# Graph layer with 34 periods of 47 edge tiles in place of 32 periods of 50: a blind prediction and its test

### What is the reference?

```python
# x: (12500, 128) nodes; src, dst: 212500 edges, sorted by dst
h = relu(layernorm(x))
msg = relu(h[src] @ W1a.T) @ W1b.T
sums = segment_sum(msg, dst, 12500)
cnt = segment_sum(ones, dst, 12500)
agg = layer_norm(sums / max(cnt, 1), ln1_g, ln1_b)
fx = layer_norm(h + (h - agg) * w, ln2_g, ln2_b)
out = x + relu(concat([fx, agg]) @ W2a.T) @ W2b.T
```

### Which lines change?

A period has six chunks of 6, 5, 6, 5, 6 and 5 gathered tiles in place of six of six. It therefore has 33 ticks and 47 tiles, 14 of them dense as before. 34 periods fit instead of 32, and 27 gathered tiles are left for the end instead of 25. Of the 1661 tiles 476 are dense instead of 448 and 1185 gathered or raw instead of 1213; the raw ones are 64 as before (`RAWS` now says so), so that the last two periods have none. The rest of the diff makes the places of chunks and halves follow from the list of sizes, takes the counting products at the start chunk by chunk, and keeps two node tiles of one lane 15 ticks apart.

```diff
--- before.py
+++ after.py
@@ -25,16 +25,19 @@
 DWIN = 12
 DCOL = 128
 STRIDE = 136
-CH = 6
-NCH = 6
+CHS = (6, 5) * 3
+CH = max(CHS)
+NCH = len(CHS)
 NPRE = 6
-RAWS = 71
+RAWS = 64
 
 NSEL = 6
 WIN = 64
-PER = DN + CH * NCH
-TICKS = CH * NCH
-HALF = TICKS // 2
+TICKS = sum(CHS)
+PER = DN + TICKS
+
+CAT = tuple(sum(CHS[:c]) for c in range(NCH))
+HALF = CAT[NCH // 2]
 WIDTH = 704
 ROW = 386
 
@@ -69,11 +72,23 @@
         if s < NPRE:
             return s * CH
         if s < NM:
-            return PRE + (s - NPRE) // NCH * PER + DN + (s - NPRE) % NCH * CH
+            return PRE + (s - NPRE) // NCH * PER + DN + CAT[(s - NPRE) % NCH]
         return PRE + NP * PER + (s - NM) * CH
 
     def chunk_tiles(s):
-        return min(CH, ET - chunk_first(s))
+        return CHS[(s - NPRE) % NCH] if NPRE <= s < NM else min(CH, ET - chunk_first(s))
+
+
+    def chunk_tick(s):
+        return sum(chunk_tiles(i) for i in range(s))
+
+    chunk_at = {chunk_tick(s) + k: (s, k) for s in range(NS) for k in range(chunk_tiles(s))}
+
+
+    def raw_at(p):
+        r, o = divmod(p - PRE, TICKS)
+        g, o = (2 * r, o) if o < HALF else (2 * r + 1, o - HALF)
+        return (g, o) if 0 <= g < NRAW else (0, -1)
 
     def chunk_period(s):
         return max(s - NPRE, 0) // NCH
@@ -84,10 +99,10 @@
 
     def raw_of(s, k):
         g, last = divmod(s - NPRE, NCH // 2)
-        return g if last == NCH // 2 - 1 and k == CH - 1 and 0 <= g < NRAW else None
+        return g if last == NCH // 2 - 1 and k == chunk_tiles(s) - 1 and 0 <= g < NRAW else None
 
     def raw_tile(g):
-        return PRE + g // 2 * PER + DN + CH * (NCH // 2) * (g % 2 + 1) - 1
+        return PRE + g // 2 * PER + DN + (TICKS if g % 2 else HALF) - 1
 
 
     fills, filled = {}, {}
@@ -128,6 +143,8 @@
         assert len(fresh) <= 4, (r, len(fresh))
         for i, t in enumerate(fresh):
             start[t] = begins(r + 1) + 5 + i * (9 if len(fresh) > 2 else 14)
+            if t > 1:
+                start[t] = max(start[t], start[t - 2] + 15)
     T_LAST = begins(NP)
     free = [start[t] + 15 for t in range(done[NP - 1] - 2, done[NP - 1])]
     free = dict(zip((done[NP - 1] % 2, 1 - done[NP - 1] % 2), free)) | {2: T_LAST, 3: T_LAST}
@@ -596,7 +613,10 @@
             pe.wait_ge(dst_set, 1)
             by_period = key[0:1, PRE:PRE + NP * PER].rearrange("p (r k) -> p r k", k=PER)
             nc.tensor.matmul(ps[:, 6, 0:ND], ones[0:1, :], by_period[:, :, 0:DN], start=True, stop=True)
-            nc.tensor.matmul(ps[:, 5, 0:NP * NCH], ones[0:1, :], by_period[:, :, DN:PER:CH], start=True, stop=True)
+            by_chunk = ps[:, 5, 0:NP * NCH].rearrange("p (r c) -> p r c", c=NCH)
+            for c in range(NCH):
+                nc.tensor.matmul(by_chunk[:, :, c:c + 1], ones[0:1, :], by_period[:, :, DN + CAT[c]:DN + CAT[c] + 1],
+                                 start=True, stop=True)
             nc.tensor.matmul(ps[:, 4, 0:NPRE], ones[0:1, :], key[0:1, 0:PRE:CH], start=True, stop=True)
             nc.tensor.matmul(ps[:, 4, NPRE:NPRE + NS - NM], ones[0:1, :], key[0:1, PRE + NP * PER:ET:CH],
                              start=True, stop=True).then_inc(base_sent, 1)
@@ -700,7 +720,7 @@
             with pe.If(flag == 0):
                 for p in range(TICKS_ALL):
                     if p < END:
-                        s, k = p // CH, p % CH
+                        s, k = chunk_at[p]
                         if k == 0:
                             begin_chunk(s)
                         add_tile(s, k)
@@ -725,10 +745,10 @@
                             hidden(t, q)
                         if o == 13:
                             project(t, q)
-                    g, o = divmod(p - PRE, HALF)
-                    if 0 <= g < NRAW and o == 6:
+                    g, o = raw_at(p)
+                    if o == 6:
                         turn_raw(g)
-                    if 0 <= g < NRAW and o == 8:
+                    if o == 8:
                         multiply_raw(g)
                     for b in build_at.get(p, ()):
                         build(b)
@@ -907,7 +927,7 @@
                 act.wait_ge(e_made, g + 1)
                 if s >= 4:
                     act.wait_ge(chunk_used, s - 3)
-                nc.scalar.activation(gat[:, s % 4, (CH - 1) * D:CH * D], pEr, ACT.Relu).then_inc(e_msg, 1)
+                nc.scalar.activation(gat[:, s % 4, (chunk_tiles(s) - 1) * D:chunk_tiles(s) * D], pEr, ACT.Relu).then_inc(e_msg, 1)
 
             act.wait_ge(m_r, NB)
             nc.scalar.activation(blocks[:, 0:4 * BATCH * D], ones[:, 0:1].broadcast_to([P, 4 * BATCH * D]),
@@ -944,14 +964,14 @@
                             scale_fx(*at)
                         if o == 12:
                             relu_hidden(*at)
-                    g, o = divmod(p - PRE, HALF)
-                    if 0 <= g < NRAW and o == 3:
+                    g, o = raw_at(p)
+                    if o == 3:
                         raw_std(g)
-                    if 0 <= g < NRAW and o == 5:
+                    if o == 5:
                         raw_h(g)
-                    if 0 <= g < NRAW and o == 7:
+                    if o == 7:
                         raw_keep(g)
-                    if 0 <= g < NRAW and o == 9:
+                    if o == 9:
                         raw_relu(g)
                     if p in convert_at:
                         b = convert_at[p]
@@ -1028,9 +1048,9 @@
                 dve.wait_ge(dst_set, 1)
                 nc.vector.tensor_tensor(by_period[:, :, 0:DN], by_period[:, :, 0:DN], dense_b, ALU.subtract)
                 for c in range(NCH):
-                    a = DN + c * CH
-                    nc.vector.tensor_tensor(by_period[:, :, a:a + CH], by_period[:, :, a:a + CH],
-                                            chunk_b[:, :, c:c + 1].broadcast_to([P, NP, CH]), ALU.subtract)
+                    a, n = DN + CAT[c], CHS[c]
+                    nc.vector.tensor_tensor(by_period[:, :, a:a + n], by_period[:, :, a:a + n],
+                                            chunk_b[:, :, c:c + 1].broadcast_to([P, NP, n]), ALU.subtract)
                 for s in (*range(NPRE), *range(NM, NS)):
                     tiles, at = key[:, chunk_first(s):chunk_first(s) + chunk_tiles(s)], base_at(s)
                     nc.vector.tensor_scalar(tiles, tiles, base_b[:, at:at + 1], None, ALU.subtract)
@@ -1315,8 +1335,9 @@
 
                 for p in range(-1, TICKS_ALL):
                     if p >= 0:
-                        if p % CH == 0 and 0 < p // CH < NS:
-                            add_chunk(p // CH - 1)
+                        s, k = chunk_at.get(p, (0, -1))
+                        if k == 0 and s:
+                            add_chunk(s - 1)
                         if p == END:
                             add_chunk(NS - 1)
                         for r in range(NP):
@@ -1339,15 +1360,16 @@
                                 mix_norm(*at)
                             if o == 14:
                                 residual(*at)
-                        g, o = divmod(p - PRE, HALF)
-                        if 0 <= g < NRAW and o == 2:
+                        g, o = raw_at(p)
+                        if o == 2:
                             raw_stats(g)
-                        if 0 <= g < NRAW and o == 4:
+                        if o == 4:
                             raw_scale(g)
-                        if p % CH == 1 and p // CH + 2 < NS:
-                            ready_hot(p // CH + 2)
-                        if p % CH == 2 and p // CH + 2 < NS:
-                            ready_counts(p // CH + 2)
+                        s, k = chunk_at.get(p, (0, -1))
+                        if k == 1 and s + 2 < NS:
+                            ready_hot(s + 2)
+                        if k == 2 and s + 2 < NS:
+                            ready_counts(s + 2)
                     if p == PRE - 1:
                         dve.wait_ge(c_low, NB)
                         nc.vector.memset(blocks[:, RB:NT * STRIDE // 2], 0.0).then_inc(rest_zero, 1)
```

### What does the profiler show before the change?

One profiled execution on the slowest core, in us unless ns is written; L12 is line 12 of the kernel. 1 busy time (PEld: TensorE's weight loads), 2 busy tenths in 40 slices (PEclk: granted clock), 3 DMA queues, 4 the chain that ended last, 5 costly groups with the idle time before them and its releaser, 6 DMA issues.

```text
span 1580.8 us, 34765 instructions
## 1 busy us (share of the span) xinstructions
PE 1404.2 (89%) x9535; PEld 1055.2 (67%) x9535; DVE 1186.1 (75%) x4400; ACT 982.7 (62%) x2443; POOL 1190.6 (75%) x1223
## 2 busy tenths in 40 slices
PE   3634999999999999999999999999999999999987
PEld 3523777766766766677767667766777767667766
DVE  5789778777777877787777777777777777777754
ACT  4936666666666666666666666666666666666632
POOL 7778777777777777777777777777777777777774
PEclk8965999999999999999999999999999999999995
DMA  8821122222222222222222222222222222222221
GB/s 219 225 80 39 49 60 66 60 63 63 59 63 63 63 63 60 60 63 61 61 64 63 60 63 63 63 63 60 63 63 61 63 63 61 61 63 63 63 66 42
DMA packets 98756, 109.43 MB, mean 69 GB/s; under 512 B 25158, under 2 KB 79162, under 8 KB 98570
## 3 DMA queue, kind: packets, MB, share of 16 engines
q0 software_dynamic: 38816, 79.57, 19.4%
q1 hardware_dynamic: 59754, 27.67, 6.3%
HBM read 94.33 MB, written 12.82 MB: 68 GB/s over the span
## 4 chain that ended last, share of the span: by engine, by line
POOL 67%; issue 22%; DVE 6%; PE 3%; ACT 1%; DMA 1%; DVEq 0%; SPq 0%; POOLq 0%; ACTq 0%
POOL gh L510 67%; PE ps L581 1%; DVE blocks L1142 1%; DVE mem L1181 1%; DVE mem L1177 1%; DVE st L1113 0%; PE ps L572 0%; DVE ones_hot L1194 0%; DMA gh<-in_src_dram 0%; PE ps L555 0%; DVE hot_sum L1207 0%; DMA gh<-messages,idx 0%; DVE gh L1201 0%; ACT mem L831 0%; ACT blocks L781 0%
## 5 line engine op out<-in xcount | busy, mean ns | idle before, releaser
L510 POOL DMA_INDIRECT gh<-messages,idx x1149 | 1126.1, 980 | 351.8 <-issue 349.3
L853 ACT CAST blocks<-ps 128x396 f32 (+1 forms) x1344 | 679.3, 507 | 426.5 <-PE ps L676 369.3
L687 PE MATMUL ps<-mem,blocks 128*128 128x385 bf16 x3136 | 693.5, 327 | 0.0
L665 PEld LDWEIGHTS ps<-gh 128*128 128x128 f32 x2426 | 410.8, 195 | 195.1 <-DMA gh<-messages,idx 150.2
L665 PE MATMUL ps<-gh 128*128 128x64 f32 x2426 | 450.4, 269 | 60.6 <-DMA gh<-messages,idx 53.4
L676 PE MATMUL ps<-ones_hot 128*128 128x396 bf16 (+1 forms) x1344 | 422.5, 333 | 38.5 <-ACT blocks L853 23.6
L1194 DVE TENSOR_SCALAR ones_hot<-iota_r,key 128x396 bf16<-128x396 f16 (+1 forms) x1344 | 414.9, 334 | 1.5 <-PE ps L676 1.3
L687 PEld LDWEIGHTS ps<-mem,blocks 128*128 128x128 bf16 x3136 | 305.8, 98 | 148.1
L1215 DVE TENSOR_TENSOR nodes<-nodes,ps 128x128 f32 x203 | 58.3, 287 | 198.3 <-PE ps L665 187.8
L676 PEld LDWEIGHTS ps<-ones_hot 128*128 128x128 bf16 x1344 | 161.0, 120 | 63.1 <-DVE ones_hot L1194 43.3
L1207 DVE TENSOR_REDUCE hot_sum<-gh 128x64 f32<-128x384 f32 x203 | 161.8, 797 | 0.2
(11 more groups left out here) (199 smaller groups left out, 1569.9 us busy)
## 6 DMA issues: line engine op xcount, KB each, us to landing
gh<-messages,idx POOLq DMA_INDIRECT x1149, 2.5
nodes<-in_x_dram SPq DMA_DIRECT2D x95, 64.0 KB
out_dram<-nodes SPq DMA_DIRECT2D x95, 64.0 KB
mem<-in_x_dram SPq DMA_DIRECT2D x13, 448.0 KB
messages<-mem SPq DMA_DIRECT2D x12, 448.0 KB, 4.0
messages<-blocks SPq DMA_DIRECT2D x2, 448.0 KB, 3.1
mem<-in_x_dram,idx POOLq DMA_INDIRECT x54
gh<-in_src_dram SPq DMA_DIRECT2D x1, 768.0 KB
```

Of the source, the lines that this page charges most:

```text
L510: return nc.gpsimd.indirect_dma_start(out=gat[:, s % 4, k * D:(k + 1) * D], out_offset=None, in_=table, in_offset=bass.IndirectOffsetOnAxi ...
L665: last = nc.tensor.matmul(psS[s % 2], gat[:, s % 4, k * D:(k + 1) * D], hot[:, s % 4, k, :], start=k == 0, stop=k == n - 1)
L687: last = nc.tensor.matmul(psD, A[:, hi, 0:DCOL], parts[:, hi, 0:3 * D + 1], start=hi == 0, stop=hi == NT - 1)
L853: nc.scalar.copy(A[:, hi0:hi1, ds(at, DWIN)], psA[b % 2][:, 0:n].rearrange("p (i c) -> p i c", c=DWIN)).then_inc(taken, 1)
```

### How fast was the old version?

| | |
|---|---|
| median of three runs | 1585.29 us |
| profiled execution, its own time | 1582.63 us |
| span of the profile | 1580.8 us, 34765 instructions |
| PE busy | 1404.2 us (89%) |
| weight loads (PEld) busy | 1055.2 us (67%) |
| DVE busy | 1186.1 us (75%) |
| ACT busy | 982.7 us (62%) |
| POOL busy | 1190.6 us (75%) |
| mean granted TensorE clock | 0.961 of full speed |

### What did the forecast say?

The prediction took GpSimd's stream of gathers as the limit for most of the time: 1585.3 us less 36 us for 28 gathers is 1549 us, plus 5 us allowed for TensorE falling behind, 1554 us, between 1545 and 1579 us.

### Faster or slower?

Faster: a run takes 1.7% less time than it did.

The changed kernel takes 1556.13 us (median; 1555.46 to 1558.27) against 1584.76 us before on the same chip: ratio 0.9827, 95% interval 0.9813 to 0.9842. That is 28.6 us faster; the forecast was 1554 us. The profiled execution took 1556.29 us, with a span of 1554.5 us.

What follows compares the result with a forecast made beforehand.

Steps and rivals of the forecast that it cites:

- The sum: Whole kernel: 28 fewer gathers at 1.286 us on GpSimd save 36 us, from 1585.3 to 1549 us.
- Can TensorE follow?: TensorE per period: some 279 records, 38.5 us at 138 ns, against GpSimd's 39.9 us; it probably just keeps up.
- The strongest other side: Periods with TensorE as limit, no denser: 34 of 42.3 us, ending about 1611 us; slower by over 0.2%: chance 0.11.
- The allowance of 5 us: Periods in which TensorE falls behind GpSimd: 5 us added to 1549 us, giving 1554 us.

### Why was the prediction right?

**The main cause.** The kernel became 28.6 us faster because GpSimd issues 28 gathers fewer, 1121 instead of 1149, on the stream that sets its time. Shown from both sides: the old kernel with 28 fetches left out, and nothing else changed, took 1550.78 us instead of 1585.11 us; the changed kernel with 28 fetches more (raw tiles made ordinary ones) took 1594.49 us instead of 1556.13 us.

**The sum.** The prediction took 28 x 1.286 = 36 us, with 1.286 us as busy time and issue of one gather. The two runs measured 34.3 and 38.4 us, on either side of it. Neither is clean to a microsecond: in both profiles the first gather started later than in the kernel compared with (by 1.8 and 1.6 us), and in the second the gathers lasted 986 ns instead of 981 ns, some 5 us in all, of which the cause is open. Between the profiles before and after the change the span fell by 26.3 us: of the 36 us, GpSimd's waits for TensorE took back about 8 us (14.6 us in 21 waits, of which 0.3 us each is ordinary issue), and gathers of 981 ns instead of 980 ns about 1.5 us.

**Can TensorE follow?** The prediction saw that this decides, and that TensorE's busy time is elastic (147 ns a record in an ordinary stretch of the old trace, 138 ns in its densest 20 us). It put a period of the changed kernel at about 279 records and 138 ns, 38.5 us. The answer was right, the size a little too good. With 34 more fetches left out TensorE became the limit and its period was 39.0 us, 0.5 us above that estimate. It was busy for 38.3 us of them (196.28 of 200 us); the rest is waits, which the prediction named and did not count. The changed kernel's period was 39.6 us. So the gain from fewer gathers ends very soon after this change: 34 more of them gave 16.7 us, not 44 us.

**The strongest other side**, 1611 us with TensorE as the limit and no denser than before, did not occur. The changed TensorE took 1389 records in 200 us at 141 ns of busy time each where it had taken 1309 at 145 ns, and its idle time in them fell from 9.9 to 4.5 us: between 300 and 1500 us its products had waited 43.6 us for gathers, and now waited 1.6 us.

**The allowance of 5 us** had the wrong reason. It was meant for periods in which TensorE falls behind; almost none did: in the 1200 us of the middle 17 of 940 gathers waited for TensorE, 0.3 us at most each. The middle did issue four gathers fewer than before in the same time, some 5 us; but the idle time before a gather stayed at 0.305 us (287.7/944 and 286.5/940), so that the gathers themselves lasted a little longer, of which no run tells the cause. What cost most was a thing that the prediction did not look at, one line of the diff: twice after the second period two node tiles of one lane are only 15 ticks apart, where the old order had at least 18 between them. The load of the x rows of the later tile is issued only after the store of the earlier one. ScalarE waited 5.4 us for the first of these loads and TensorE 5.5 us for ScalarE; the granted clock was 0.64 for the next 8 us; ScalarE waited 3.6 us for the second load and TensorE another 3.1 us; then GpSimd waited 7.6 us for TensorE. With 18 ticks the kernel took 1549.72 us: 6.4 us of the 36 had been given back there. Shorter periods had moved the last steps of a node tile, its store and the next load onto the path. That the 5 us allowed came near these 6.4 us is luck.

**What the chain says now.** The chain that the profile follows back from the last instruction lies, in the changed kernel, on TensorE for 60% and on GpSimd for 8%, the old one's on GpSimd for 67%. Yet 28 gathers more cost their full price. A likely reason, which no run tests: with two engines nearly level, four chunk buffers between them and TensorE behind by a part of these, the chain follows the one that ends later, which need not be the one that paces. By the Trainium skill, Perfetto Trace Analysis, section "Identifying the Most-Contended Engine", GpSimd's occupancy is a fair measure of how near it is to its limit, and the engine with the most is improved first (TensorE is judged by other measures there). This trace does not bear that out: GpSimd was busy for 75% before and after, DVE for 75% and 78%, and GpSimd set the pace. Its 0.3 us of issue between two gathers is not counted as busy; beyond that issue it stood idle for only about 8 us from its first gather (87.7 us) to its last (1536.5 us).

### What carries over to other kernels?

Price work on a stream that never waits by its full interval, busy time and issue, and check the engine that has to follow by its densest stretch, not by its mean busy time; but take the densest stretch as a bound that a mix of work need not reach. When a schedule is made shorter, look for orders that were just long enough for a chain of steps, such as a load that is issued only after the last steps and the store of an earlier tile. When two engines are nearly level, don't read the limit off the chain alone: take work from each and see which one answers.

### What did the runs show of the hardware?

TensorE's modelled busy time is not a fixed price: at a full granted clock its records took 145 ns in the old kernel, 141 ns in the changed one and 196.28/1397 = 140 ns with 34 fetches fewer, where it was the limit. This is not the mix alone: from 900 to 1100 us a product of a gathered tile took 60.9/332 = 183 ns of busy time before and 57.4/338 = 170 ns after, one of the 98 products 100.8/455 = 222 ns and 107.8/499 = 216 ns. And one gap of 5.5 us in TensorE cost more than itself: for the next 8 us its granted clock was 0.64 and a record took 205 ns.
